# Field interaction: steps of four matmuls and one multiplication of 2048 columns, PSUM as two slots of four banks

### What is the reference?

```python
xi = x[:, IDX_I, :]
xj = x[:, IDX_J, :]
out = jnp.einsum('bpd,ped->bpe', xi, W) * xj   # [4096, 496, 64]
```

### What does the change do?

A step is now four matmuls into four banks, two on each half of the partitions, and one multiplication of 2048 columns. The steps of two inside a group of four fields and the inner steps become one "own" step of four matmuls with a multiplication of 1024 columns and two of 64 x 512. A tile has 64 steps in place of 128 (56 of four, 8 own). PSUM holds two slots of four banks. The own steps of a group of slabs come ahead of the steps among the group's own slabs, so the order of the blocks, and with it that of the matrices, is another. Where an own step crosses from one store's place to the next, the wait for that place is made within the step. The ring, the stores and the loads stay.

```diff
     steps = []
-    for group in range(SLABS // LOAD_SLABS):
+    for group in range(LOADS):
         slabs = range(group * LOAD_SLABS, (group + 1) * LOAD_SLABS)
-        for k in range(slabs.stop // 2):
-            receivers = [m for m in slabs if m > 2 * k + 1]
-            inside = 2 * k in slabs
-            if inside and k % 2:
-                steps.append(("inner", k))
-            steps += [("two", 4 * k, 4 * k + 2, m) for m in receivers]
-            if inside:
-                steps.append(("two", 4 * k, 4 * k + 1, 2 * k + 1))
-            steps += [("two", 4 * k + 3, 4 * k + 1, m) for m in receivers]
-            if inside and k % 2 == 0:
-                steps.append(("inner", k))
+        steps += [("four", k, m) for k in range(slabs.start // 2) for m in slabs]
+        quads = range(slabs.start // 2, slabs.stop // 2)
+        steps += [("own", k) for k in quads]
+        steps += [("four", k, m) for k in quads for m in slabs if m > 2 * k + 1]
     return steps
...
+def matmuls(step):
+
+
+    k = step[1]
+
+    def with_slab(h, i, m):
+        return h, i, tuple((i, j) for j in fields_of_slab(m))
+
+    if step[0] == "four":
+        return [with_slab(h, i, step[2]) for h, i in ((0, 4 * k), (1, 4 * k + 2), (0, 4 * k + 3), (1, 4 * k + 1))]
+    return [with_slab(0, 4 * k, 2 * k + 1), with_slab(1, 4 * k + 1, 2 * k + 1),
+            (1, 4 * k + 2, ((4 * k + 2, 4 * k + 3), None)), (0, 4 * k, (None, (4 * k, 4 * k + 1)))]
+
+
 def block_pairs(step):
 
-    if step[0] == "inner":
-        k = step[1]
-        return [((4 * k + 2, 4 * k + 3), (4 * k, 4 * k + 1))]
-    return [tuple((i, j) for j in fields_of_slab(step[3])) for i in step[1:3]]
+    pairs = [pairs for _, _, pairs in matmuls(step)]
+    if step[0] == "four":
+        return pairs
+    inner = (pairs[2][0], pairs[3][1])
+    return [inner] + pairs[:2] if step[1] % 2 else pairs[:2] + [inner]
...
-    BANKS = 2
-    PSUM_SLOTS = 4
+    BANKS = 4
+    PSUM_SLOTS = 2
...
+            def ring(block):
+
+                s, q = divmod(block, STORE_BLOCKS)
+                if q == 0 and s >= STORE_SLOTS:
+                    dve.wait_ge(stored[s % STORE_SLOTS], 16 * (s // STORE_SLOTS))
+                return (s % STORE_SLOTS * STORE_BLOCKS + q) * COLS
+
             for t in range(TILES):
                 x_seen = 0
                 for o, step in enumerate(STEPS):
                     slot = (t * N_STEPS + o) % PSUM_SLOTS
-                    s, q = divmod(t * BLOCKS + first_block[o], STORE_BLOCKS)
-                    if q == 0 and s >= STORE_SLOTS:
-                        dve.wait_ge(stored[s % STORE_SLOTS], 16 * (s // STORE_SLOTS))
+                    block = t * BLOCKS + first_block[o]
                     while x_seen <= max(slabs_read(step)) // LOAD_SLABS:
                         dve.wait_ge(x_loaded[x_seen], x_count(t, x_seen))
                         x_seen += 1
+
+                    def slab(block, banks, m):
+                        at = ring(block)
+                        return nc.vector.tensor_tensor(
+                            store_ring[:, at:at + banks * COLS].rearrange("p (q b) -> p q b", q=banks),
+                            products[:, slot, :banks * COLS].rearrange("p (q b) -> p q b", q=banks),
+                            x_t[:, m:m + 1, :].to_broadcast([P, banks, COLS]), ALU.mult)
+
+                    def inner(block, k):
+                        at = ring(block)
+                        for h, m in enumerate((2 * k + 1, 2 * k)):
+                            last = nc.vector.tensor_tensor(
+                                store_ring[half(h), at:at + COLS],
+                                products[half(h), slot, (2 + h) * COLS:(3 + h) * COLS], x_t[half(h), m, :], ALU.mult)
+                        return last
+
                     dve.wait_ge(step_ready, t * N_STEPS + o + 1)
-                    at = (s % STORE_SLOTS * STORE_BLOCKS + q) * COLS
-                    if step[0] == "inner":
-                        for h, m in enumerate((2 * step[1] + 1, 2 * step[1])):
-                            last = nc.vector.tensor_tensor(
-                                store_ring[half(h), at:at + COLS], products[half(h), slot, h * COLS:(h + 1) * COLS],
-                                x_t[half(h), m, :], ALU.mult)
+                    if step[0] == "four":
+                        slab(block, 4, step[2]).then_inc(step_done, 1)
+                    elif step[1] % 2:
+                        inner(block, step[1])
+                        slab(block + 1, 2, 2 * step[1] + 1).then_inc(step_done, 1)
                     else:
-                        last = nc.vector.tensor_tensor(
-                            store_ring[:, at:at + 2 * COLS].rearrange("p (q b) -> p q b", q=2),
-                            products[:, slot, :].rearrange("p (q b) -> p q b", q=2),
-                            x_t[:, step[3]:step[3] + 1, :].to_broadcast([P, 2, COLS]), ALU.mult)
-                    last.then_inc(step_done, 1)
+                        slab(block, 2, 2 * step[1] + 1)
+                        inner(block + 2, step[1]).then_inc(step_done, 1)
...
-                    for h, sender in enumerate((lower, upper)):
-                        at = W_WINDOWS[o][h] * DIM
-                        last = nc.tensor.matmul(products[:, slot, banks[h] * COLS:(banks[h] + 1) * COLS],
+                    for bank, (h, sender, _) in enumerate(matmuls(step)):
+                        at = W_WINDOWS[o][bank] * DIM
+                        last = nc.tensor.matmul(products[:, slot, bank * COLS:(bank + 1) * COLS],
                                                 w_t[half(h), at:at + P], x_t[half(h), sender // 2, :],
                                                 start=True, stop=True)
                     last.then_inc(step_ready, 1)
```

More of the change, by code:

```diff
@@ L71, in weight_columns @@
     for step in STEPS:
-        if step[0] == "inner":
[L73 to L80, removed]
+        windows.append([])
+        for h, _, pairs in matmuls(step):
+            windows[-1].append(len(sides[h]) - (pairs[0] is None))
+            sides[h].extend(pair_index(*p) for p in pairs if p)
     return sides, windows
@@ L109, in slabs_read @@
     def slabs_read(step):
-        if step[0] == "inner":
-            return {2 * step[1], 2 * step[1] + 1}
-        return {step[3], step[1] // 2, step[2] // 2}
+        quad = {2 * step[1], 2 * step[1] + 1}
+        return quad | {step[2]} if step[0] == "four" else quad
     load_free = [max(o for o, s in enumerate(STEPS) if any(m // LOAD_SLABS == g for m in slabs_read(s)))
@@ L116, in field_interaction_kernel @@
     w_load_end = [max((max(w) + 2 - 1) // W_LOAD_PAIRS for w in W_WINDOWS[:o + 1]) for o in range(N_STEPS)]
-    w_load_end = [min(e, W_LOADS - 1) for e in w_load_end]
     def steps_of_blocks(n):
@@ L198, in _ @@
                         x_seen += 1
-                    dve.wait_ge(step_ready, t * N_STEPS + o + 1)
-                    at = (s % STORE_SLOTS * STORE_BLOCKS + q) * COLS
-                    if step[0] == "inner":
-                        for h, m in enumerate((2 * step[1] + 1, 2 * step[1])):
-                            last = nc.vector.tensor_tensor(
-                                store_ring[half(h), at:at + COLS], products[half(h), slot, h * COLS:(h + 1) * COLS],
-                                x_t[half(h), m, :], ALU.mult)
-                    else:
-                        last = nc.vector.tensor_tensor(
-                            store_ring[:, at:at + 2 * COLS].rearrange("p (q b) -> p q b", q=2),
-                            products[:, slot, :].rearrange("p (q b) -> p q b", q=2),
-                            x_t[:, step[3]:step[3] + 1, :].to_broadcast([P, 2, COLS]), ALU.mult)
-                    last.then_inc(step_done, 1)
+                    def slab(block, banks, m):
[11 more added lines that the diff above has]
+                        return last
+                    dve.wait_ge(step_ready, t * N_STEPS + o + 1)
+                    if step[0] == "four":
[3 more added lines that the diff above has]
+                        slab(block + 1, 2, 2 * step[1] + 1).then_inc(step_done, 1)
+                    else:
+                        slab(block, 2, 2 * step[1] + 1)
+                        inner(block + 2, step[1]).then_inc(step_done, 1)
         @block.tensor
@@ L221, in _ @@
                         pe.wait_ge(step_done, so_far - PSUM_SLOTS + 1)
[L222 to L228, removed]
+                    while x_seen <= (2 * step[1] + 1) // LOAD_SLABS:
                         pe.wait_ge(x_loaded[x_seen], x_count(t, x_seen))
```

### Where does the old version spend its time?

One profiled execution on the slowest core, in us unless ns is written; L12 is line 12 of the kernel. 1 busy time (PEld: TensorE's weight loads), 2 busy tenths in 40 slices (PEclk: granted clock), 3 DMA queues, 4 the chain that ended last, 5 costly groups with the idle time before them and its releaser, 6 DMA issues.

```text
span 1323.2 us, 9615 instructions
## 1 busy us (share of the span) xinstructions
PE 1160.4 (88%) x4096; PEld 324.0 (24%) x4096; DVE 1181.4 (89%) x1088; POOL 0.2 (0%) x4
## 2 busy tenths in 40 slices
PE   6999989988898798998789989899889998899890
PEld 2222222222222222222222222222222222222220
DVE  5999989989899798998899989899899998899991
POOL 0000000000000000000000000000000000000000
PEclk9999989999999998999899999999999998999995
DMA  9999999999999999999999999999999999999996
GB/s 392 435 430 427 433 429 431 432 426 429 431 434 429 426 429 427 435 430 423 427 433 431 430 427 427 434 429 436 423 430 430 430 436 423 426 433 428 433 430 272
DMA packets 21358, 562.40 MB, mean 425 GB/s; under 512 B 2371, under 2 KB 2371, under 8 KB 3395
## 3 DMA queue, kind: packets, MB, share of 16 engines
q1 hardware_dynamic: 17856, 520.10, 91.6%
q10 hardware_dynamic: 3459, 41.68, 7.5%
HBM read 41.68 MB, written 520.09 MB: 425 GB/s over the span
## 4 chain that ended last, share of the span: by engine, by line
DMA 61%; DVE 33%; issue 3%; PE 0%; DVEq 0%; ACTq 0%
DMA out_laid<-store_ring 61%; DVE store_ring L207 29%; DVE store_ring L203 4%; DMA w_t<-in_w 1%; PE products L236 0%; DVEq L125 0%; ACTq L175 0%
## 5 line engine op out<-in xcount | busy, mean ns | idle before, releaser
L236 PE MATMUL products<-x_t,w_t 64*128 64x512 f32 x4096 | 1160.4, 651 | 130.6 <-DVE store_ring L207 99.4
L207 DVE TENSOR_TENSOR store_ring<-products,x_t 128x1024 f32<-128x1024 f32 x960 | 1096.1, 1218 | 111.5 <-DMA out_laid<-store_ring 92.2
L236 PEld LDWEIGHTS products<-x_t,w_t 64*128 64x128 f32 x4096 | 324.0, 189 | 966.1 <-DVE store_ring L207 867.0
L203 DVE TENSOR_TENSOR store_ring<-products,x_t 64x512 f32<-64x512 f32 x128 | 87.9, 687 | 2.0
L260 POOL MEMSET const-bfloat16-1.0<- 128x1 bf16 x1 | 0.1, 102 | 0.0
L260 POOL MEMSET const-uint8-127<- 128x1 uint8 x1 | 0.1, 102 | 0.0
L260 POOL MEMSET const-float32-0.0<- 128x1 f32 x1 | 0.1, 99 | 0.2 <-issue 0.2
L260 POOL MEMSET const-float32-1.0<- 128x1 f32 x1 | 0.1, 99 | 0.0
## 6 DMA issues: line engine op xcount, KB each, us to landing
out_laid<-store_ring SPq DMA_DIRECT2D x124, 4096.0 KB, 30.3
x_t<-in_x ACTq DMA_DIRECT2D x15, 2048.0 KB, 19.9
w_t<-in_w ACTq DMA_DIRECT2D x8, 992.0 KB, 20.5
x_t<-in_x ACTq DMA_DIRECT2D x1, 1088.0 KB
x_t<-in_x ACTq DMA_DIRECT2D x1, 960.0 KB
```

What stands on the lines that cost most here:

```text
L203: last = nc.vector.tensor_tensor(store_ring[half(h), at:at + COLS], products[half(h), slot, h * COLS:(h + 1) * COLS], x_t[half(h), m, :], ...
L207: last = nc.vector.tensor_tensor(store_ring[:, at:at + 2 * COLS].rearrange("p (q b) -> p q b", q=2), products[:, slot, :].rearrange("p (q ...
L236: last = nc.tensor.matmul(products[:, slot, banks[h] * COLS:(banks[h] + 1) * COLS], w_t[half(h), at:at + P], x_t[half(h), sender // 2, :], ...
```

### How long did it take before?

| what | before |
|---|---|
| time, median of 3 runs | 1325.12 us (1324.62 to 1325.17) |
| the profiled execution: time, span in the profile | 1325.03 us, 1323.2 us |
| busy: TensorE, VectorE | 1160.4 us (88%), 1181.4 us (89%) |
| read and written in HBM | 41.68 MB, 520.09 MB: 425 GB/s over the span |
| chain that ended last | transfers 61%, VectorE 33% |
| VectorE waited for stores | 92.2 us in 69 waits |
| first matmul, first store issued | 11.01 us, 23.45 us |
| last multiplication | starts at 1293.62 us |

### What happened to the run time?

The edit hardly moved the run time (-0.2%).

| | time, median | ratio to before |
|---|---|---|
| before | 1324.74 us | |
| after | 1322.29 us | 0.998 (0.9974 to 0.9987) |

A forecast was written before the change was run, and what follows sets the result against it. The prediction took the DMA transfers to bound the kernel, with bytes, stores and ring unchanged. VectorE's gain becoming waiting, PSUM's slack absorbed and the later start nearly hidden summed to 0 to 1 us: 1325.5 us, range 1322.5 to 1329.

The forecast's parts named there:

- Same: Whole kernel: the outcome that the time stays the same, given 0.66, against faster 0.13 and slower 0.21.
- the sum: Whole kernel: all terms together were forecast to cost 0 to 1 us.
- the transfers set the pace: Steady state: DMA transfers, not engines, set the time; 124 stores of 4 MB, one per 10.7 us, unchanged.
- a late start: Start: first store issued some 4 us later, near 28 us; loads keep DMA busy to about 30 us, hiding nearly all.
- VectorE's gain: Steady state: a store's 16 blocks need 9.0 to 9.1 us against 10.7 us of transfer; saving becomes store-slot wait.
- PSUM's lost slack: Two PSUM slots: TensorE fills four banks in about 2.0 us with handover, still under VectorE's 2.28 us.
- the stall that was described: Low-clock stretches: a fill needs 3.4 us and stalls VectorE; about three queued stores absorb short stretches.
- The way to slower that was named: Start: the late first store leaves DMA engines dry, so all of its 4 us come through: 1329 us.

### Why the prediction missed by a little

The time fell from 1324.74 to 1322.29 us, by 0.18%, where 1325.5 us was forecast: just under the low end of 1322.5 us. "Same" was held likeliest and the change is small, but the sum put it at 0 to 1 us slower, and it is 2.45 us faster.

- **That the transfers set the pace was right; that this pace is fixed was wrong.** The prediction said that the DMA sets the pace, that bytes, stores and ring stay, and that therefore at most a late start could change the time (0 to 1 us slower). The first half holds: the stores need 1212 us on 16 engines in both kernels. The second is the step that failed. The end is set by the last of the 16 engines, not by their mean, and that one is slowed by the events of the compute engines, their instructions and semaphore updates: its excess over the 1213 ns that a 32 KB packet takes elsewhere, summed over its 992 store packets, fell from 22.6 to 20.3 us, and its last packet ended 3.0 us earlier. The change removed 456 instructions, 448 of them VectorE's, and 1022 semaphore updates, and that is where the time came from. Adding 1536 semaphore updates that nobody waits for to the new kernel, and nothing else, brought it to 1324.19 us, 0.85 us under the kernel before timed beside it (1325.04 us), and the excess to 22.1 us; adding 1024 one-byte writes on idle GpSimd brought it to 1324.88 us, where it took 1322.50 us without them, and the excess to 22.5 us; signalling only after every second step in the kernel before, 1023 updates less, brought that from 1325.04 to 1323.76 us. At 2.3 ns an instruction (from GpSimd's writes) and 1.2 ns an update (from the excess with the added ones), 456 x 2.3 + 1022 x 1.2 ns is 2.3 us of the 2.45.
- **VectorE's gain was off the path, as forecast, but went into another wait.** A multiplication of 2048 columns was put at 2.28 us; it lasts 2.29 us, and they follow each other every 2.20 us, so a store's 16 blocks take 8.8 us (9.0 to 9.1 forecast) against 10.7 us for its transfer. The wait that grew is not that for a store slot (92.2 us before, 88.9 after), as the prediction had it, but that for TensorE (18.1 and 43.6 us). With each done as two of 1024 columns the kernel took 1323.64 us, 1.40 us under the kernel before timed beside it (1325.04 us). So 1.05 us of the 2.45 were lost, and 448 instructions at 2.3 ns are 1.0 us: the width as such has little or no share.
- **PSUM's lost slack was harmless, as forecast.** Filling four banks was put at 1.7 us and at about 2.0 us with the handover. At the full clock the matmuls of a fill take 1.99 us and start 0.21 us after the one before them ended, so the sum was 0.2 us short; but 2.20 us is just the pace of VectorE's multiplications, which therefore do not wait. The timeline of the start (start, us; first multiplication, first store, three fills):

```profile
14.94 1.23 DVE L208 TENSOR_TENSOR store_ring<-products,x_t 128x1024 f32<-128x1024 f32 x1 [14.94 <-PE products L248]
...
27.44 17.91 SPq L162 DMA_DIRECT2D out_laid<-store_ring  x3
...
27.46 1.99 PE L248 MATMUL products<-x_t,w_t 64*128 64x512 f32 x8 [0.21 <-DVE store_ring L208]
...
29.66 1.99 PE L248 MATMUL products<-x_t,w_t 64*128 64x512 f32 x8 [0.21 <-DVE store_ring L208]
...
31.86 1.99 PE L248 MATMUL products<-x_t,w_t 64*128 64x512 f32 x8 [0.21 <-DVE store_ring L208]
```

  At the low clock the stall that was described does happen. Here after a wait for a store (start, us; VectorE's multiplications and TensorE's matmuls):

```profile
952.39 4.49 DVE L208 TENSOR_TENSOR store_ring<-products,x_t 128x2048 f32<-128x2048 f32 x2 [3.87 <-DMA out_laid<-store_ring]
...
954.73 8.16 PE L248 MATMUL products<-x_t,w_t 64*128 64x512 f32 x24 [4.17 <-DVE store_ring L208]
...
958.57 2.29 DVE L208 TENSOR_TENSOR store_ring<-products,x_t 128x2048 f32<-128x2048 f32 x1 [1.69 <-PE products L248]
...
961.20 4.49 DVE L208 TENSOR_TENSOR store_ring<-products,x_t 128x2048 f32<-128x2048 f32 x2 [0.34 <-PE products L248]
```

  and the windows around it, where the clock is the figure after GpSimd's busy time:

```profile
954.00:958.00 4.00, 3.27 (x8) 1.53 (x10) 2.88 (x2) 0.00 (x0) 0.50 1.08 467
...
962.00:966.00 4.00, 3.14 (x16) 1.02 (x14) 4.00 (x3) 0.00 (x0) 1.00 0.95 410
```

  TensorE had stood idle for 4.17 us, was granted 0.50 of its clock (1.2 GHz) and filled a slot so slowly that VectorE waited 1.69 us. From 962 us on it shows 1.00 again. All of VectorE's waits for TensorE come to 43.6 us in 24 times, 14.9 of them at the start, and the queue of stores absorbs them: the DMA's share stays near 1.00 in those windows.
- **The later start was hidden, as forecast.** The first store was put near 28 us and is issued at 27.44 us instead of 23.45. The kernel before with only its blocks in the new order, its first store at 26.19 us, took 1324.88 us: no difference. The way to slower that was named, DMA engines that run dry at the start, did not happen.

A rival cause was VectorE's code, fetched over the DMA: 11 packets of 8 KB before, 7 after. In the trace such a packet takes 0.31 us, and the store packet behind it lasts 1.56 instead of 1.21 us, 0.66 us together. But the engine that carries all but one of them is not the last: it ended 1.3 us ahead of the slow one before and 1.7 us after. So fewer of them alone could not have moved the end. They may have cleared the way for it: with 11 packets that engine ended at 1329.9 to 1332.3 us in four traces, and after, the slow one ended at 1330.6 us. With signals after every second step, where the 11 packets stayed, the two ended only 0.2 us apart. Whether the whole 2.45 us would have come with 11 packets, no run here shows.

What stays open is by what road the events reach that engine. The Trainium skill (NOTIFIC — Programmer's Manual, section "1.2 The design, and what it trades") describes how engines report events as 16-byte records that are written to rings in memory. Whether the writing of such records is what the slow engine shares its time with, no run here shows; nor whether a launch in which no events are recorded would gain the same, since every timed run here has a recorded span.

### What carries over to other kernels?

When the DMA is full from end to end, the mean of its engines doesn't set the time, the last one does: look at how the DMA's share falls off after the last multiplication, and follow the engine that ends last. In this kernel each instruction less was worth 2.3 ns and each semaphore update less 1.2 ns, and the instructions cost as much on an engine that nothing waits for, so differences of a few tenths of a per cent between such kernels should be held against their event counts before width, order or slack is credited. Halving the signals between TensorE and VectorE alone brought half of what the whole change did (1.28 of 2.45 us).

### What was not expected of the hardware?

One of the 16 DMA engines took about 23 ns (2%) longer for each 32 KB packet than the rest while the compute engines worked, and 0.5 ns or less once they had stopped. That excess followed the number of instructions (VectorE's multiplications and GpSimd's one-byte writes were varied) and of semaphore updates to within 0.13 us in eight runs. A fetch of 8 KB of code costs the DMA engine that carries it twice its own 0.31 us, because the packet behind it is late as well.
